# Cutting keys and queries into bf16 parts: one rounding on ScalarE, the remainder taken from the PSUM bank on VectorE

## The chip, the cores and the metric

One NeuronCore of a Trainium2 chip runs the whole layer. The metric is device microseconds of one execution; lower is better. The core has a TensorE (PE, matmuls into PSUM), a VectorE (DVE), a ScalarE (ACT), a GpSimd (POOL) and a SyncE (SP), which here does nothing but issue DMAs. Each engine works through its own list of instructions in order, and the engines meet at semaphores.

## The reference

The input x has 1024 rows of 256 floats. A layer norm is taken of it, then causal attention with 16 heads of 16 columns and a routed low-rank feed-forward, and both are added to x:

```python
xn = _layernorm(x)
Q = (xn @ Wq.T + bq).reshape(B, S, H, d_head) * scale      # scale = 16 ** -0.25
K = (xn @ Wk.T + bk).reshape(B, S, H, d_head) * scale
V = (xn @ Wv.T + bv).reshape(B, S, H, d_head)
scores = where(causal, einsum('bqhd,bkhd->bhqk', Q, K), -inf)
attn_out = softmax(scores) @ V, then @ Wo.T + bo
logits = xn @ Wr.T + br; e = argmax, w = max of softmax(logits)    # 8 experts
ffn_out = w * (xn @ A[e].T) @ B[e].T / 64
out = x + attn_out + ffn_out
```

## The kernel before, in words

**Keys and queries.** They are made in eight items `kq` 0 to 7: for each half c of the columns and each half j of the rows one item for k and one for q (line 104). An item is a product of 128 columns by 512 rows, six matmuls into one PSUM bank, of operands that were split into a high and a low half (`high_half` on ACT, line 640; `low_half` on DVE, line 714) so that two fp32r matmul operands carry the precision of fp32. From the bank the item is cut into three bf16 parts that add up to the fp32 value. ACT reads the bank twice (`keys_queries`, lines 610 and 612): once into `full` in fp32 and once into part 0 in bf16, both with bias and scale. DVE then does three instructions (`cut`, lines 723 to 725): the remainder `rest = full - part0`, part 1 as the bf16 of `rest`, and part 2 as `rest - part1`. SP writes the parts to DRAM (`to_scratch`, three DMAs) and fetches them back with heads stacked along the contraction axis (`to_stack`); a score is then one bf16 matmul over 96 rows.

**Fills and banks.** Everything that PE puts into a bank for the other engines outside the score loop is a "fill". The first 23 fills, `N_PRE` (lines 81 to 83: the transposed weights and x, `kq` 0 to 3, the router, the values), use four banks in turn; a fill waits until the fill four places earlier has been read (line 849). The other fills (lines 87 to 90: `kq` 4 to 7 and, for each 128 rows, `h`, `ht` and `y` of the feed-forward) share one bank, `misc`, with the transposes `m`, `turn`, `hT` and the output products `out`; each of them waits until the use before has been read (`free_misc`, line 970). Which engine's count frees a fill's bank is in `reader` (line 92). That of `kq` is ACT: the bank is free when line 612 has run, and `cut` needs only `full`.

**The score loop.** Eight units (4 heads by 512 query rows, line 51). For a unit PE makes exact score tiles (`mx`, line 967), from which DVE takes the row maxima (lines 792 and 794). `m` turns the negated maxima into rows (PE line 992, ACT line 619), and two small DMAs write them beside the queries (line 532). Only then may the unit's transposed scores (`st`, line 1037) run, with the maxima in the product; ACT takes the exponential (line 669), POOL hides the upper triangle of diagonal blocks (line 581), and PE weighs the values (`pv`, line 1051).

**The order.** PE's order is written out before the run by a planner (lines 115 to 254). It keeps a time for each engine and for `misc`, and it puts `mx` tiles and late fills where it believes that PE would wait otherwise. For a late `kq` it books 1150 on ACT and 1800 on DVE, and sets `misc` free 1800 before the booked end on DVE (lines 186 to 193). DVE's and SP's orders follow from PE's: the `cut` of a late `kq` comes at the next fill that is complete (line 277) or when an `mx` needs its stack (line 299), and `m` is put into SP's list where PE has it (line 309).

Of the kernel before, what the change touches and what calls it, by code (L numbers as in the profile page):

```python
# [17 lines left out]
F32 = mybir.dt.float32  # L18
# [6 lines left out]
P = 128  # L25
# [4 lines left out]
def layer_kernel(nc, X, Wq, bq, Wk, bk, Wv, bv, Wo, bo, A, B, Wr, br, out):  # L30
# [41 lines left out]
    for u, (g, j) in enumerate(units):  # L72
        for qb in range(HB * j, HB * j + HB):
            for h in range(G):
# [14 lines left out]
              ("y", 3), ("h", 6), ("ht", 5), ("y", 4), ("ht", 6), ("h", 7), ("y", 5), ("ht", 7), ("y", 6),  # L89
              ("y", 7)]  # L90
    SPLIT = ("wk", "wq", "wv", "x", "at")
    reader = {"wk": "dve", "wq": "dve", "x": "dve", "kq": "act", "wr": "act", "lt": "act", "lg": "dve", "wv": "dve",
              "at": "dve", "v": "dve", "bt": "act", "wo": "act", "h": "dve", "ht": "act", "y": "dve"}

    def read_by(i):
# [48 lines left out]
    def put(what, k):  # L144
# [13 lines left out]
        if what == "st":  # L158
            w = HALF - P * max(0, steps[k[0]][1] - HB * units[steps[k[0]][0]][1])
            exp_end[k] = engine("act", engine("pe", 0, 2 * w / 2.4) + 70, 120 + 2 * w / 1.2)  # L160
        elif what == "pv":
            u, kb = steps[k[0]]
            engine("pe", 0, 4 * (HALF - P * max(0, kb - HB * units[u][1])) / 2.2)
            if k[0] == last_step[u]:
                engine("act", now["pe"], 480)
        elif what == "mx":
            u, w = mx_tiles[k[0]][0], mx_tiles[k[0]][4]
            taken.append(engine("dve", engine("pe", 0, w / 2.4) + 70, 75 + w / 0.96))
            if k[0] + 1 == mx_end[u]:
                split_at[u] = engine("dve", 0, 450)  # L170
                rows_due.append(u)
        elif what == "m":
            now["misc"] = engine("act", engine("pe", 0, 220) + 70, 480)
            m_ready[k[0]] = now["misc"] + 2800
        elif what == "turn":
            now["misc"] = engine("dve", engine("pe", 0, 220) + 70, 600)
        elif what == "hT":
            now["misc"] = engine("act", engine("pe", 0, 220) + 70, 480)
        elif what == "out":
            now["misc"] = engine("dve", engine("pe", 0, 860) + 70, 600)  # L180
        elif what == "fill":
            kind, i = k[0]
            length = {"kq": 1290 // n_parts, "v": 1290, "h": 1290 // PARTS_OF["h"], "ht": 220, "y": 1720 // PARTS_OF["y"], "lt": 1100}.get(kind, 220)
            end = engine("pe", 0, length) + 70
            if kind in SPLIT or kind == "kq":
                end = engine("act", end, 1150 if kind == "kq" else 480)
                end = engine("dve", 0 if kind == "kq" and i > 3 else end, 1800 if kind == "kq" else 600)
                if kind == "kq":
                    stack_at[i] = end + 6000
            else:  # L190
                end = engine(reader[kind], end, 600 if reader[kind] == "dve" else 480)
            if at_fill[k[0]] >= N_PRE:
                now["misc"] = end - (1800 if kind == "kq" else 0)

    def between(start=None, by=0):

# [75 lines left out]
            dma_jobs.append(("get", gets_due.pop(0)))  # L272

    for w, k in pe_jobs:
        if w == "fill":
            what, i = k[0]
            if cuts_due:
# [34 lines left out]
    for w, k in pe_jobs:  # L312
        if w == "fill":
            if k[0] in split_fills:
                act_jobs.append(("high", k[0]))
                if k[0] == ("wq", 0):
                    act_jobs.append(("std", 1))
            elif reader[k[0][0]] == "act":
                act_jobs.append(("fill", k[0]))
            if k[0] == ("v", 2):  # L320
                act_jobs.append(("exp_router", 0))
# [9 lines left out]
    with ExitStack() as ctx:  # L331
# [40 lines left out]
        std = sb("std", [P, T])  # L372
        rstd = sb("rstd", [P, T])
        nmr = sb("nmr", [P, T])
        full = sb("full", [P, 2, HALF])
        rest = sb("rest", [P, 2, HALF])
        NPT = 3
        parts = sb("parts", [P, NPT, 3, HALF], BF16)
# [207 lines left out]
        def _(act):  # L586
# [14 lines left out]
            def keys_queries(i):  # L601
                w, c, j = kq_items[i]
                src = take(("kq", i))
                if i == 0:
                    act.wait_ge(s_bias, 1)
                if i >= 2:
                    act.wait_ge(s_parts, i - 1)
                if i >= NPT:
                    act.wait_ge(s_scr[i - NPT], 48)
                nc.scalar.activation(full[:, i % 2, :], src, ACT.Identity, bias=half_bias[w][:, c:c + 1],  # L610
                                     scale=SCALE)
                nc.scalar.activation(parts[:, i % NPT, 0, :], src, ACT.Identity,  # L612
                                     bias=half_bias[w][:, c:c + 1], scale=SCALE).then_inc(read_act, 1)

            def maximum_rows(u):
                act.wait_ge(m_turned, u + 1)
# [21 lines left out]
                    copy_fill(f, hmT[:, i % 2].rearrange("p c n -> p (c n)"))  # L638

            def high_half(f):  # L640
                nc.scalar.copy(halves(f)[0], take(f)).then_inc(s_high, 1)

            def router_exp(_):
                act.wait_ge(s_lm, 1)
# [32 lines left out]
        def _(dve):  # L677
# [36 lines left out]
            def low_half(f):  # L714
                high, low = halves(f)
                dve.wait_ge(s_high, split_fills.index(f) + 1)
                nc.vector.tensor_tensor(low, take(f), high.bitcast(F32), ALU.subtract).then_inc(read_dve, 1)  # L717

            def cut(i):

                slot = parts[:, i % NPT]
                dve.wait_ge(read_act, read_by(at_fill[("kq", i)])[1])
                link(nc.vector.tensor_tensor(rest[:, i % 2, :], full[:, i % 2, :], slot[:, 0, :], ALU.subtract))  # L723
                link(nc.vector.tensor_copy(slot[:, 1, :], rest[:, i % 2, :]))
                nc.vector.tensor_tensor(slot[:, 2, :], rest[:, i % 2, :], slot[:, 1, :], ALU.subtract)\
                  .then_inc(s_parts, 1)
# [360 lines left out]
```

## Time and profile before

| | |
|---|---|
| time, median of 2 runs | 222.94 us (221.82 and 224.06) |
| the profiled execution | 223.45 us; its span, first to last instruction, 221.6 us |
| busy: PE, DVE, ACT, POOL | 191.8, 153.5, 107.1, 32.3 us of the span |
| mean granted TensorE clock | 0.977 |

The profile describes the one profiled execution. A view by windows gives each engine's busy time in a stretch; the timeline gives instructions in order of time, neighbours of one kind merged, with the idle time before them and what ended it in square brackets; a granted clock of 1.00 is 2.4 GHz and 0.50 is 1.2 GHz. Three stretches have to be told apart: the start to about 38 us (norm, weights, the first 23 fills), a transition from 38 to about 72 us (first maxima, late `kq`), and the score loop.

### The profile page before, as it was taken

The numbers are of one execution on the slowest core, as the hardware profiler recorded it, in microseconds if no ns is written. First come the engines' busy times: TensorE is split into PE (matmuls) and PEld (weight loads), VectorE is DVE, ScalarE is ACT, GpSimd is POOL, SyncE is SP. The second block draws the span as 40 slices with busy tenths as digits, with TensorE's granted clock in tenths as the row PEclk, the third lists the DMA queues.
The fourth block names the chain that finished last, engine by engine and source line by source line (L and its number), as shares of the span: only waits on it lengthen the run. The fifth ranks groups of instructions, "written<-read, shape, count | busy, mean of one in ns | idle before, by whom it ended". The sixth has DMA issues, their size and how long they took to land.

```text
span 221.6 us, 3485 instructions
## 1 busy us (share of the span) xinstructions
PE 191.8 (87%) x1204; PEld 99.7 (45%) x1204; DVE 153.5 (69%) x459; ACT 107.1 (48%) x159; POOL 32.3 (15%) x62
## 2 busy tenths in 40 slices
PE   0286998776997988789999999999999999999954
PEld 0265696434553534434435542345434333564532
DVE  2687678996787689887787788878886876011312
ACT  0337464022553731029654567538564777467620
POOL 8119000000031220000013001210012002222400
PEclk9999999996799999999999999999999999999997
DMA  5790899968376460000000000000000000000202
GB/s 189 230 203 17 298 246 313 233 196 239 91 229 143 148 142 0 0 1 3 0 0 6 0 1 0 1 4 0 3 0 3 1 4 0 1 3 0 95 3 95
DMA packets 18275, 17.41 MB, mean 79 GB/s; under 512 B 3562, under 2 KB 17202, under 8 KB 18258
## 3 DMA queue, kind: packets, MB, share of 16 engines
q1 hardware_dynamic: 18258, 17.19, 27.5%
q8 instruction: 10, 0.16, 0.3%
q14 instruction: 7, 0.06, 0.1%
HBM read 9.71 MB, written 7.34 MB: 77 GB/s over the span
## 4 chain that ended last, share of the span: by engine, by line
PE 68%; DVE 18%; issue 4%; DMA 4%; ACT 2%; SPq 1%; POOLq 0%; POOL 0%; DVEq 0%
PE bank L1051 15%; PE bank L967 15%; PE st L1037 13%; PE bank L856 6%; DVE masked L794 6%; PE bank L951 6%; PE st L856 5%; PE bank L1022 3%; DVE pm L792 2%; DMA bias_q<-in_L_attn_bq 2%; DMA q_stack<-mrow 2%; PE bank L1000 2%; DVE xnT L717 1%; PE bank L862 1%; DVE hm L770 1%
## 5 line engine op out<-in xcount | busy, mean ns | idle before, releaser
L669 ACT ACTIVATE prob<-st 128x1024 f32<-128x1024 f32 (+3 forms) x96 | 73.6, 812 | 45.8 <-PE st L1037 45.8
L794 DVE CUSTOM_DVE_ANT_0 masked<-bank,causal 128x128 bf16<-128x128 f32 (+3 forms) x128 | 60.1, 485 | 9.9 <-PE bank L967 9.4
L967 PE MATMUL bank<-k_stack,q_stack 96*128 96x512 bf16 (+3 forms) x192 | 56.0, 338 | 8.7 <-DVE pm L794 5.4
L792 DVE TENSOR_REDUCE pm<-bank 128x1 f32<-128x512 f32 x64 | 44.1, 689 | 14.4 <-PE bank L967 13.6
L581 POOL TENSOR_SCALAR_AFFINE_SELECT prob<-prob 128x512 f32<-128x512 f32 x32 | 20.4, 637 | 168.2 <-ACT prob L669 168.2
L1037 PE MATMUL st<-q_stack,k_stack 98*128 98x512 bf16 (+3 forms) x192 | 42.9, 329 | 1.1 <-DMA q_stack<-mrow 1.1
L967 PEld LDWEIGHTS bank<-k_stack,q_stack 96*128 96x128 bf16 x192 | 16.2, 98 | 54.8 <-DVE pm L794 34.2
L1051 PE MATMUL bank<-prob,v_aug 128*32 128x512 f32 (+3 forms) x384 | 40.7, 498 | 0.2 <-POOL prob L581 0.2
L1037 PEld LDWEIGHTS st<-q_stack,k_stack 98*128 98x128 bf16 x192 | 17.3, 99 | 11.3 <-issue 1.5
L951 PE MATMUL bank<-b_T,hmT 128*128 128x256 f32 x64 | 17.0, 387 | 0.0
L856 PE MATMUL bank<-a_T,xnT 128*128 128x512 f32 x48 | 15.3, 437 | 0.0
L1051 PEld LDWEIGHTS bank<-prob,v_aug 128*32 128x32 f32 x384 | 7.7, 108 | 14.0 <-issue 12.0
L951 PEld LDWEIGHTS bank<-b_T,hmT 128*128 128x128 f32 x64 | 11.3, 190 | 3.2 <-ACT mrow L619 0.8
L592 ACT COPY hmT<-bank 128x512 f32<-128x512 f32 x8 | 4.8, 595 | 15.6 <-PE bank L862 15.6
L833 DVE TENSOR_TENSOR x_sb<-bank,x_sb 128x512 f32<-128x512 f32 x8 | 5.5, 691 | 9.3 <-PE bank L1022 9.2
L780 DVE SCALAR_TENSOR_TENSOR x_sb<-bank,wgt,x_sb 128x256 f32<-128x256 f32 x8 | 3.9, 483 | 10.9 <-PE bank L951 10.9
L794 DVE DVE_READ_ACCUMULATOR2_ANT pm<- 128x1 f32 x128 | 10.6, 83 | 0.0
L1022 PE MATMUL bank<-wo_T,headsT 128*128 128x256 f32 x32 | 9.7, 437 | 0.8 <-ACT headsT L660 0.8
L862 PE MATMUL st<-ident,prob 128*128 128x128 f32 x32 | 5.5, 313 | 5.1 <-DMA prob<-in_L_attn_Wk 5.1
L856 PEld LDWEIGHTS bank<-a_T,xnT 128*128 128x128 f32 x48 | 8.5, 190 | 2.3 <-issue 0.4
L619 ACT COPY mrow<-bank 8x512 bf16<-8x512 bf16 x8 | 4.6, 573 | 9.3 <-PE bank L992 9.3
L723 DVE TENSOR_TENSOR rest<-full,parts 128x512 f32<-128x512 f32 x8 | 6.0, 746 | 4.0 <-ACT parts L612 4.0
(98 smaller groups left out, 172.4 us busy)
## 6 DMA issues: line engine op xcount, KB each, us to landing
stack_scratch<-parts SPq DMA_DIRECT2D x8, 384.0 KB, 3.4
k_stack<-stack_scratch SPq DMA_DIRECT2D x4, 768.0 KB, 5.7
q_stack<-stack_scratch SPq DMA_DIRECT2D x4, 768.0 KB, 6.3
stack_scratch<-parts SPq DMA_DIRECT2D x8, 256.0 KB, 3.5
x_sb<-in_L_attn_X SPq DMA_DIRECT2D x2, 512.0 KB, 4.7
stack_scratch<-parts SPq DMA_DIRECT2D x8, 128.0 KB, 4.3
out_dram<-x_sb SPq DMA_DIRECT2D x4, 256.0 KB, 2.1
prob<-in_L_ffn_A SPq DMA_DIRECT2D x1, 512.0 KB, 6.5
```

The costliest lines, as they stand in the source:

```text
L581: nc.gpsimd.affine_select(out=seen, in_=seen, compare_op=ALU.is_ge, fill=0.0, base=0, pattern=[[0, G], [1, P]], channel_multiplier=-1)\
L669: nc.scalar.activation(prob[:, s % NP, 2 * hp:2 * hp + 2, 0:w], st[hp][:, :, 0:w], ACT.Exp)\
L723: link(nc.vector.tensor_tensor(rest[:, i % 2, :], full[:, i % 2, :], slot[:, 0, :], ALU.subtract))
L792: nc.vector.reduce_max(pm[:, u % 2, 0, h, b:b + 1], src[:, 0:w], AX.X).then_inc(mx_taken, 1)
L794: nc.vector.tensor_tensor_reduce(out=masked[:, i % 2, 0:w], in0=src[:, 0:w], in1=causal[:, HALF - w:HALF], scale=1.0, scalar=LOW, op0=ALU. ...
L856: last = nc.tensor.matmul(dst, stationary(a, k), moving(b, k), start=n == 0, stop=n == len(terms) - 1)
L862: last = nc.tensor.transpose(dst[:, k * n:k * n + n], src, ident[0:n, 0:n])
L951: last = nc.tensor.matmul(bank_of(at_fill[f])[:, 0:D], hmT[:, t % 2, q, :], b_T[:, q, :], start=q == 0, stop=q == ERC - 1)
L967: nc.tensor.matmul(mx_bank[i % 2][:, 0:w], stack["q"][0:KR, hh, qb * P:(qb + 1) * P], stack["k"][0:KR, hh, k0:k0 + w], start=True, stop=Tr ...
L1022: last = nc.tensor.matmul(out_bank(k)[:, b * D:(b + 1) * D], headsT[:, n % 2, q * P:(q + 1) * P], wo_T[:, c, :], start=True, stop=True)
L1037: last = nc.tensor.matmul(st[hp][:, h, 0:w], stack["k"][0:MR, hh, kb * P:(kb + 1) * P], stack["q"][0:MR, hh, q0:q0 + w], start=True, stop= ...
L1051: last = nc.tensor.matmul(acc_bank[h * VW:(h + 1) * VW, q0:HALF], v_aug[:, kb, g * G + h, :], prob[:, s % NP, h, 0:HALF - q0], start=kb == ...
```

## The change

ACT now reads a `kq` bank once: it writes part 0 alone, with the bias and without a scale. DVE's first instruction of `cut` reads the bank itself, adds the bias and subtracts part 0 in one `scalar_tensor_tensor`. So the bank is freed by DVE (`reader["kq"]` is "dve", and line 723's successor increments `read_dve`), and `full` is gone, together with ACT's wait on it. The scale is folded into the halves of Wk and Wq: ACT's copy becomes a `mul`, and DVE's subtraction a `scalar_tensor_tensor`. The planner books 600 for the ACT step and frees `misc` 1100 before DVE's booked end. And a `cut` that is due is put on DVE's list, and its DMAs on SP's, ahead of the next `m`, `turn`, `hT`, `out` or first part of a fill, since these are what waits for the bank.

```diff
-    reader = {... "kq": "act", ...}
+    reader = {... "kq": "dve", ...}
...
-                end = engine("act", end, 1150 if kind == "kq" else 480)
+                end = engine("act", end, 600 if kind == "kq" else 480)
...
-                now["misc"] = end - (1800 if kind == "kq" else 0)
+                now["misc"] = end - (1100 if kind == "kq" else 0)
...
     for w, k in pe_jobs:
+        if cuts_due and (w in ("m", "turn", "hT", "out") or (w == "part" and k[1] == 0)):
+            cut_now(cuts_due.pop())
+            get_all_but(1)
...
-            elif reader[k[0][0]] == "act":
+            elif reader[k[0][0]] == "act" or k[0][0] == "kq":
                 act_jobs.append(("fill", k[0]))
...
-        full = sb("full", [P, 2, HALF])
...
-                if i >= 2:
-                    act.wait_ge(s_parts, i - 1)
                 if i >= NPT:
                     act.wait_ge(s_scr[i - NPT], 48)
-                nc.scalar.activation(full[:, i % 2, :], src, ACT.Identity, bias=half_bias[w][:, c:c + 1],
-                                     scale=SCALE)
                 nc.scalar.activation(parts[:, i % NPT, 0, :], src, ACT.Identity,
-                                     bias=half_bias[w][:, c:c + 1], scale=SCALE).then_inc(read_act, 1)
+                                     bias=half_bias[w][:, c:c + 1]).then_inc(s_part1, 1)
...
             def high_half(f):
-                nc.scalar.copy(halves(f)[0], take(f)).then_inc(s_high, 1)
+                if f[0] in ("wk", "wq"):
+                    nc.scalar.mul(halves(f)[0], take(f), SCALE).then_inc(s_high, 1)
+                else:
+                    nc.scalar.copy(halves(f)[0], take(f)).then_inc(s_high, 1)
...
             def low_half(f):
...
+                if f[0] in ("wk", "wq"):
+                    nc.vector.scalar_tensor_tensor(low, take(f), SCALE, high.bitcast(F32), ALU.mult, ALU.subtract)\
+                      .then_inc(read_dve, 1)
...
             def cut(i):
                 slot = parts[:, i % NPT]
-                dve.wait_ge(read_act, read_by(at_fill[("kq", i)])[1])
-                link(nc.vector.tensor_tensor(rest[:, i % 2, :], full[:, i % 2, :], slot[:, 0, :], ALU.subtract))
+                w, c, j = kq_items[i]
+                dve.wait_ge(s_part1, i + 1)
+                nc.vector.scalar_tensor_tensor(rest[:, i % 2, :], take(("kq", i)), half_bias[w][:, c:c + 1], slot[:, 0, :],
+                                               ALU.add, ALU.subtract).then_inc(read_dve, 1)
+                dve.wait_ge(read_dve, read_by(at_fill[("kq", i)])[1])
                 link(nc.vector.tensor_copy(slot[:, 1, :], rest[:, i % 2, :]))
                 nc.vector.tensor_tensor(slot[:, 2, :], rest[:, i % 2, :], slot[:, 1, :], ALU.subtract)\
                   .then_inc(s_parts, 1)
```

## Rows read from the trace of the kernel before

**Rows 1.** Windows: stretch, length, busy time and instructions by engine, PEclk, DMA
```profile
24.00:36.00 12.00, 12.00 (x113) 10.48 (x113) 8.45 (x23) 7.18 (x12) 0.00 (x0) 1.00 1.02 279
36.00:45.00 9.00, 6.28 (x28) 3.48 (x26) 8.53 (x30) 1.27 (x2) 0.00 (x0) 1.00 0.92 245
50.00:55.00 5.00, 3.31 (x17) 1.98 (x17) 3.20 (x12) 1.41 (x3) 0.00 (x0) 0.69 0.82 231
110.00:130.00 20.00, 19.91 (x131) 9.55 (x130) 16.44 (x46) 10.58 (x16) 2.55 (x4) 1.00 0.01 2
```

**Rows 2.** Timeline of ACT around kq 0: start, duration, engine, line, instruction, tiles
```profile
16.60 0.69 ACT L610 ACTIVATE full<-st,half_bk 128x512 f32<-128x512 f32 x1 [2.89 <-PE st L856]
17.19 0.68 ACT L612 ACTIVATE parts<-st,half_bk 128x512 bf16<-128x512 f32 x1
```

**Rows 3.** Timeline of DVE from 17 to 23 us, the first cut and what stands behind it
```profile
17.90 1.14 DVE L723 TENSOR_TENSOR rest<-full,parts 128x512 f32<-128x512 f32 x1 [1.76 <-ACT parts L612]
...
19.95 1.09 DVE L725 TENSOR_TENSOR parts<-rest,parts 128x512 bf16<-128x512 f32 x1
20.97 1.27 DVE L717 TENSOR_TENSOR xnT<-st,xnT 128x512 fp32r<-128x512 f32 x2
```

**Rows 4.** Timeline of POOL and of PE in the same stretch
```profile
15.70 6.62 POOL L574 TENSOR_TENSOR x_sb<-x_sb,early 128x256 f32<-128x256 f32 x8 [9.52 <-DVE xn_sb L711]
...
18.08 1.64 PE L856 MATMUL st<-xnT,wq_T 128*128 128x512 f32 x6
...
22.39 1.63 PE L856 MATMUL st<-xnT,wk_T 128*128 128x512 f32 x6 [2.24 <-DVE xnT L717]
```

**Rows 5.** Lines by form: busy us and mean ns of DVE's instructions of these kinds
```profile
L780 DVE SCALAR_TENSOR_TENSOR x_sb<-bank,wgt,x_sb 128x256 f32<-128x256 f32 x8 | 3.9, 483 | 10.9 <-PE bank L951 10.9
L815 DVE TENSOR_TENSOR xn_sb<-bank,rsum 128x256 f32<-128x256 f32 x8 | 3.4, 425 | 0.3
L833 DVE TENSOR_TENSOR x_sb<-bank,x_sb 128x512 f32<-128x512 f32 x8 | 5.5, 691 | 9.3 <-PE bank L1022 9.2
```

**Rows 6.** What the line of the remainder took: min/median/max, from the view of line 723
```profile
L723 DVE TENSOR_TENSOR rest<-full,parts x8: 685/690/1137, 17.9 to 71.3; 128x512 f32<-128x512 f32 x8
```

**Rows 7.** Timelines of ACT, PE and DVE around kq 5 and the first row of maxima
```profile
49.56 0.68 ACT L612 ACTIVATE parts<-bank,half_bq 128x512 bf16<-128x512 f32 x1
50.72 0.57 ACT L619 COPY mrow<-bank 8x512 bf16<-8x512 bf16 x1 [0.48 <-PE bank L992]
...
50.30 0.39 PE L992 MATMUL bank<-ident_bf,mpart 128*8 128x128 bf16 x4 [0.72 <-ACT parts L612]
...
50.88 0.29 DVE L794 CUSTOM_DVE_ANT_0 masked<-bank,causal 128x128 bf16<-128x128 f32 x1 [0.97 <-PE bank L967]
51.10 0.69 DVE L723 TENSOR_TENSOR rest<-full,parts 128x512 f32<-128x512 f32 x1
```

**Rows 8.** Timelines: kq 4's ACT and DVE steps, PE's h 0
```profile
37.90 0.68 ACT L612 ACTIVATE parts<-bank,half_bk 128x512 bf16<-128x512 f32 x1
...
39.01 0.69 DVE L723 TENSOR_TENSOR rest<-full,parts 128x512 f32<-128x512 f32 x1
...
38.63 1.66 PE L856 MATMUL bank<-a_T,xnT 128*128 128x512 f32 x6
```

**Rows 9.** Windows: the first and last second at half clock between 52 and 58
```profile
52.00:53.00 1.00, 0.57 (x3) 0.09 (x1) 0.97 (x3) 0.59 (x1) 0.00 (x0) 0.50 0.94 181
57.00:58.00 1.00, 1.00 (x4) 0.47 (x4) 0.37 (x3) 0.69 (x2) 0.00 (x0) 0.50 0.05 18
```

**Rows 10.** Timeline of PE: a first score step and one that waited for its row
```profile
57.73 1.50 PE L1037 MATMUL st<-q_stack,k_stack 98*128 98x512 bf16 x4
71.51 1.04 PE L1037 MATMUL st<-q_stack,k_stack 98*128 98x512 bf16 x4 [1.13 <-DMA q_stack<-mrow]
```

**Rows 11.** Timeline of DVE at half clock: its longest waits for PE's tiles
```profile
54.94 0.42 DVE L794 CUSTOM_DVE_ANT_0 masked<-bank,causal 128x256 bf16<-128x256 f32 x1 [0.71 <-PE bank L967]
...
57.66 0.56 DVE L794 CUSTOM_DVE_ANT_0 masked<-bank,causal 128x384 bf16<-128x384 f32 x1 [0.63 <-PE bank L967]
```

More of the change, by code:

```diff
@@ L91, in layer_kernel @@
     SPLIT = ("wk", "wq", "wv", "x", "at")
-    reader = {"wk": "dve", "wq": "dve", "x": "dve", "kq": "act", "wr": "act", "lt": "act", "lg": "dve", "wv": "dve",
+    reader = {"wk": "dve", "wq": "dve", "x": "dve", "kq": "dve", "wr": "act", "lt": "act", "lg": "dve", "wv": "dve",
               "at": "dve", "v": "dve", "bt": "act", "wo": "act", "h": "dve", "ht": "act", "y": "dve"}
@@ L716, in low_half @@
                 dve.wait_ge(s_high, split_fills.index(f) + 1)
-                nc.vector.tensor_tensor(low, take(f), high.bitcast(F32), ALU.subtract).then_inc(read_dve, 1)
+                if f[0] in ("wk", "wq"):
+                    nc.vector.scalar_tensor_tensor(low, take(f), SCALE, high.bitcast(F32), ALU.mult, ALU.subtract)\
+                      .then_inc(read_dve, 1)
+                else:
+                    nc.vector.tensor_tensor(low, take(f), high.bitcast(F32), ALU.subtract).then_inc(read_dve, 1)
             def cut(i):
                 slot = parts[:, i % NPT]
-                dve.wait_ge(read_act, read_by(at_fill[("kq", i)])[1])
-                link(nc.vector.tensor_tensor(rest[:, i % 2, :], full[:, i % 2, :], slot[:, 0, :], ALU.subtract))
+                w, c, j = kq_items[i]
[3 more added lines that the diff above has]
+                dve.wait_ge(read_dve, read_by(at_fill[("kq", i)])[1])
                 link(nc.vector.tensor_copy(slot[:, 1, :], rest[:, i % 2, :]))
```

## The prediction

> **What bounds the kernel now.** I read the busy shares by engine, then the windows by stage, then the timelines of ACT, DVE, PE and SP up to 80 us with their waits, and last the groups by form for prices. The windows show three regimes [rows 1]. From 24 to 36 us PE is busy for the whole 12.00 us: the fills run back to back, so whatever lets this block start earlier moves all of it. From 36 to 45 us DVE is the busy one, 8.53 of 9.00 us, and PE has only 6.28; from 50 to 55 us neither is full (PE 3.31 of 5.00, DVE 3.20). In the score loop PE sets the pace again, 19.91 of 20.00 us in the window shown. The work of the score loop is not touched by the change, so a microsecond won before it should arrive at the end, and one that is lost as well.
>
> What starts the block at 24 us is a chain through the first cut. PE finishes `kq` 0, ACT reads it at 16.60 and again at 17.19 [rows 2], DVE cuts it from 17.90 on, and the two low halves of x that stand behind the cut start only at 20.97 [rows 3]. PE sits idle for 2.24 us on them and begins `kq` 2 at 22.39 [rows 4]. Both ACT reads and all three instructions of this cut lie on that chain. POOL runs eight additions on x from 15.70 to 22.32 [rows 4]; inside that time the remainder took 1.14 us, while the fastest of the eight took 0.685 and the middle one 0.690 [rows 3, 6]. The low halves of x ran inside it too and took 1.27 us for two, about their usual 0.64 each [rows 3]: one of their inputs comes from PSUM.
>
> **The change part by part.**
>
> *One ACT read less.* Line 612 starts 0.59 us after line 610 (17.19 - 16.60) [rows 2]. For `kq` 0 this comes off the chain: **-0.59 us**. For the other seven items nothing is won directly: in the window from 36 to 45 us ACT is busy for 1.27 of 9.00 us [rows 1].
>
> *The remainder from the bank.* No row shows this instruction at 512 columns. At 256 columns a `scalar_tensor_tensor` with a per-partition scalar and one input in PSUM took 0.483, a `tensor_tensor` with one input in PSUM 0.425; at 512 the latter took 0.691 [rows 5]. So I take 0.691 + (0.483 - 0.425) = 0.75 us. For `kq` 0 the old price is the slowed 1.14, and the new instruction has one SBUF tensor, like the low halves that were not slowed: 1.14 - 0.75 = **-0.39 us**. The bounds are 0 (it is slowed all the same) and 1.14 - 0.69 = -0.45. For the other items it costs 0.06 more than 0.69, seven times in DVE's list: 0.4 us in all, of which most lies in waits of DVE. The Trainium skill (VectorE: DVE Perf Modes, The TRN2 errata) charges an instruction of DVE 62 cycles more for a PSUM source than for an SBUF source, which speaks against this edit; by that estimate the sum below would shrink by 0.06 us. The trace disagrees: 0.691 from the bank against 0.690 from SBUF at the same 512 columns [rows 5, 6].
>
> *Scale in the weights.* ACT's `mul` in place of a copy, and DVE's subtraction with an immediate: the number of instructions stays. DVE's low half of Wk is on the way to `kq` 0; its price is between 0 and 0.06 us more (the step just taken). I take 0.
>
> *The bank is freed by DVE.* For `kq` 0, PE's `kq` 1 needs the bank. It began at 18.08; now the first step of the cut ends at 17.90 - 0.59 + 0.75 = 18.06, so it stays, and 1.64 us later there is still room before `kq` 2 would start at about 21.4 [rows 4]. That hides it; without that idle time it would cost nothing more than 0.1. For `kq` 1 to 3, PE has the three other banks to fill before it comes back to theirs, and DVE reads each within the time of those fills if it keeps up as before; I take 0. So the first stretch yields -0.59 - 0.39 = **-0.98 us**, and PE, full from there on, carries it to 36 us.
>
> *Late items.* Before, the bank was free when ACT ended: for `kq` 4 at 38.58, and `h` 0 began at 38.63. DVE's cut started at 39.01, because tiles stood ahead of it; with 0.69 for its first step the bank would be free 1.12 us later [rows 8]. What hides that is the planner, whose order I followed from the booking rules (for order only, not for times): `misc` now counts as busy 700 longer, so tile 4 goes ahead of `h` 0, DVE has a tile and two steps of the cut to do while PE works on `h` 0, and DVE, the bound there, does not idle. I take 0; without that cover it costs up to 1.12.
>
> *Kq 5 and the first row of maxima.* Before, `m` 0 stood behind `kq` 5 and began at 50.30, after ACT's second read; tile 19 stood behind `m` 0, and DVE idled 0.97 us for it with a cut on its list behind that tile [rows 7]. By the same hand-made order, `ht` 0 now takes the slot and `m` 0 comes before `kq` 5; if it does not, the cut is put ahead of `m` and fills DVE's gap. Either way that idle time should go: **-0.97 us**, with bounds of 0 and -0.97. SP's list is the danger: if `kq` 5 stays first, its three scratch DMAs stand ahead of the row's two, and the row that gates the first `st` (57.73 [rows 10]) lands later. Tiles and `ht` 1 that were finished before that `st` must then still be done by PE, so I do not count any more than the gap.
>
> Sum: -0.98 - 0.97 = -1.95. The profiled execution took 223.45 us around a span of 221.6, so 223.45 - 1.95 = 221.5. The median of the two timed runs, 222.94, lies 0.5 below the profiled time; by it the sum gives 221.0. I name **221.3 us**, between the two.
>
> **The rivals.**
>
> *A: the stretch at half clock disappears (219.5 us).* In six rows from 52 to 58 us the granted clock is 0.50, 1.2 GHz [rows 9], after a stretch in which PE was busy for only 6.28 of 9.00 us [rows 1]. DVE waited for PE's tiles three times in it, 0.71 + 0.61 + 0.63 = 1.95 us; the first and last are shown [rows 11]. If `h` 0 and the tiles interleave so that PE keeps busy, this goes: 221.5 - 1.95 = 219.5. Against it: PE still waits for DVE there, and more so with a bank that DVE frees. The Trainium skill (TensorE: Matmul & The Clock Gate, Part 1) also ties the lower level to a PE that was idle just before.
>
> *B: a second stretch at half clock (224.7 us).* Should PE idle later too, six more microseconds at 1.2 GHz, now where PE is the bound, cost half their length: 221.5 + 3.2 = 224.7. For it: the bank of `kq` 6 and 7 is held longer, and PE already waits there (1.13 us for a row [rows 10]).
>
> *C: slower, the held bank decides (225.1 us).* If the planner's order doesn't cover the holds, PE or DVE pays for `kq` 4 and 5: 1.12 us as above, and for `kq` 5 from ACT's end at 50.24 to 51.10 + 0.69 = 51.79, 1.55 us [rows 7, 8]. Sum 2.67; with the start's gain 223.45 - 0.98 + 2.67 = 225.1. It decides once the holds cost more than 0.98 in all. Against it: at 38 to 50 us DVE sets the pace, not PE.
>
> *D: hidden anyway (223 us).* The first `st` and the fifth wait for rows that come by DMA [rows 10]. If SP's longer list delays the first row by as much as the start won, only noise is left: 222.5 to 223.5.
>
> **How the numbers follow.** Forecast (220.5 to 222.5) 0.47; A 0.17; D 0.15; C 0.09; B 0.07; 0.05 for the reshuffled order of the score loop in either direction. The range 218.9 to 224.0 leaves out most of B and C and the lower edge of A. Over 2% is about what a measurement of this kernel can tell from no change, 4.5 us: faster than 218.5 needs A and all of the sum (0.09); slower than 227.4 needs C and B at once (0.03); within 2% 0.88.
>
> **What would show it.** In the profile of after: DVE's first remainder near 17.3 us at about 0.75, `kq` 2 on PE near 21.4 and the first tile on DVE near 37.0 (each 1 us earlier) bear out the first part; a remainder over 1 us refutes the step on POOL. `h` 0 on PE with a tile ahead of it, and `m` 0 ahead of `kq` 5, bear out the order; an idle PE in front of `h` 0 with DVE idle behind it shows C. The granted clock between 45 and 75 us shows A or B. If the first `st` starts over 2 us earlier and the end does not, the work was only moved behind it, and the sum of the second part is wrong.

## The result and the profile after

The changed kernel takes 226.10 us in the median (11 runs, 223.38 to 227.87) where the kernel before takes 223.42 beside it (10 runs): a ratio of **1.0172 [1.0119, 1.0225]**, slower. 221.3 us was predicted, in a range that ends at 224.0. The ratio, here and in all that follows, compares only executions within 1.5% of the fastest of their kernel, the medians are of all of them, and the profiles of e7, e9 and e10 below are of executions beyond these 1.5%. The profiled execution of after took 226.54 us around a span of 223.9. TensorE is busy for 194.9 us in place of 191.8; VectorE for 153.2 (153.5), ScalarE for 102.8 (107.1); the mean granted clock is 0.977 in both.

The timeline of after around `kq` 0 (start, duration, engine, line, instruction; in brackets the idle time before and what ended it) answers to [rows 2 to 4]:

```profile
16.21 0.69 ACT L610 ACTIVATE parts<-st,half_bk 128x512 bf16<-128x512 f32 x1 [2.88 <-PE st L864]
...
16.93 0.75 DVE L729 SCALAR_TENSOR_TENSOR rest<-st,half_bk,parts 128x512 f32<-128x512 f32 x1 [1.18 <-ACT parts L610]
17.71 0.66 DVE L732 CAST parts<-rest 128x512 bf16<-128x512 f32 x1
18.41 1.10 DVE L733 TENSOR_TENSOR parts<-rest,parts 128x512 bf16<-128x512 f32 x1
19.43 1.27 DVE L722 TENSOR_TENSOR xnT<-st,xnT 128x512 fp32r<-128x512 f32 x2
...
20.86 1.62 PE L864 MATMUL st<-xnT,wk_T 128*128 128x512 f32 x6 [0.27 <-DVE xnT L722]
```

The start does what was forecast. One read of ScalarE is gone, the remainder takes 0.75 and not 1.14, and `kq` 2 begins at 20.86 in place of 22.39. Of these 1.53 us, 0.38 are a `kq` 0 that began earlier (13.28 against 13.66); from the start of `kq` 0 to that of `kq` 2 it is 7.58 us against 8.73, **1.15 less**. VectorE's first tile starts at 36.45 in place of 37.97, so there all of the 1.53 has arrived.

The timelines of PE and SP of after from 36 to 69 us answer to [rows 7, 8, 10]:

```profile
36.80 0.44 PE L975 MATMUL bank<-k_stack,q_stack 96*128 96x128 bf16 x2 [0.49 <-DVE pm L802]
...
38.89 0.73 PE L864 MATMUL bank<-a_T,xnT 128*128 128x512 f32 x2 [1.19 <-DVE rest L729]
...
48.93 0.39 PE L1000 MATMUL bank<-ident_bf,mpart 128*8 128x128 bf16 x4 [0.56 <-ACT hmT L594]
...
50.18 1.19 PE L864 MATMUL bank<-xnT,wq_T 128*128 128x512 f32 x2
...
54.57 1.02 PE L1045 MATMUL st<-q_stack,k_stack 98*128 98x512 bf16 x4
...
63.55 0.39 PE L1000 MATMUL bank<-ident_bf,mpart 128*8 128x128 bf16 x4 [1.33 <-DVE rest L729]
...
68.72 1.04 PE L1045 MATMUL st<-q_stack,k_stack 98*128 98x512 bf16 x4 [1.06 <-DMA q_stack<-mrow]
...
64.72 1.56 SPq L521 DMA_DIRECT2D stack_scratch<-parts  x3
66.33 1.24 SPq L534 DMA_DIRECT2D q_stack<-mrow  x2
```

`m` 0 (48.93) now stands ahead of `kq` 5 (50.18), as the hand-made order had it, and the first `st` starts at 54.57 where it was 57.73, 3.16 us earlier. PE waits for VectorE's remainder, 1.19 us in front of `h` 0 and 1.33 in front of `m` 1. On SP's list item 6's three scratch DMAs stand ahead of unit 1's row, and that unit's `st` waits 1.06 us for the row. Windows of after, the first two answering to [rows 1], the others to [rows 9]:

```profile
36.00:45.00 9.00, 6.55 (x25) 2.96 (x23) 7.58 (x30) 0.69 (x1) 0.00 (x0) 0.81 1.00 238
50.00:55.00 5.00, 4.79 (x16) 2.44 (x16) 3.52 (x17) 0.69 (x1) 0.00 (x0) 0.68 0.38 81
...
40.00:41.00 1.00, 1.00 (x5) 0.48 (x4) 0.71 (x5) 0.00 (x0) 0.00 (x0) 0.50 1.12 235
...
50.00:51.00 1.00, 1.00 (x4) 0.57 (x3) 0.72 (x6) 0.00 (x0) 0.00 (x0) 0.50 1.16 246
```

The stretch at half clock did not vanish. It fell apart into two, 39.6 to 43.0 and 49.8 to 53.2, as long together as the one before.

Where the time went is seen in windows whose edges are the first `st` of unit 2, the first `st` of unit 7 and the last transposes. Of before:

```profile
98.38:202.54 104.16, 102.78 (x686) 45.31 (x686) 74.14 (x228) 64.77 (x88) 12.66 (x20) 1.00 0.01 2
202.54:212.22 9.68, 8.67 (x79) 4.26 (x76) 2.07 (x4) 6.72 (x11) 2.63 (x5) 1.00 0.16 56
```

Of after:

```profile
95.33:204.36 109.03, 107.11 (x702) 48.02 (x702) 75.63 (x233) 64.96 (x88) 12.61 (x20) 1.00 0.01 2
204.36:214.03 9.67, 8.67 (x78) 4.25 (x76) 2.07 (x4) 6.72 (x11) 2.62 (x5) 1.00 0.16 54
```

Unit 2 starts 3.05 us earlier and unit 7 starts 1.82 later. In between PE does 16 matmuls more (702 against 686), is busy for 4.33 us more and needs 4.87 more, all at full clock. By the two lists of PE these 16 are `y` 2 (8 matmuls), `h` 5 (6) and two `mx` tiles, which stood ahead of unit 2 before; nothing else crosses that point. PE's timeline has the eight of `y` 2 and the six of `h` 5 in before, ahead of 98.38:

```profile
91.52 1.53 PE L951 MATMUL bank<-b_T,hmT 128*128 128x256 f32 x6
93.16 0.65 PE L951 MATMUL bank<-b_T,hmT 128*128 128x256 f32 x2
...
95.71 1.19 PE L856 MATMUL bank<-a_T,xnT 128*128 128x512 f32 x4
97.00 0.72 PE L856 MATMUL bank<-a_T,xnT 128*128 128x512 f32 x2
```

In after `y` 2 begins behind 95.33, inside unit 2 (four such pairs up to 103 us):

```profile
100.16 0.60 PE L959 MATMUL bank<-b_T,hmT 128*128 128x256 f32 x2
```

Ahead of unit 2 PE had waits to fill (23.51 us busy of 26.87 from unit 1 to unit 2 in before); behind it, it has almost none (102.78 of 104.16). The sum to the last transposes: -0.38 (`kq` 0 began earlier) - 1.15 (start) - 1.51 (`kq` 2 to unit 2: 74.48 against 75.99) + 4.87 - 0.01 = +1.82; the rows say 214.03 - 212.22 = +1.81. The span is 2.3 us longer; the other 0.49 lie behind these transposes, where the last output products took 3.65 us in place of 3.22, and that is not explained.

### The profile page after: what moved, and what is told of

Same layout as the page of the kernel before. It is cut to its first block, busy times and chain, and to the rows that moved or that the text cites. A ratio compares the mean times of both kernels' runs of the same rounds, so it can differ in the third digit from the quotient of the medians.

```text
span 223.9 us, 3484 instructions
## 1 busy us (share of the span) xinstructions
PE 194.9 (87%) x1204; PEld 100.0 (45%) x1204; DVE 153.2 (68%) x459; ACT 102.8 (46%) x151; POOL 31.8 (14%) x62
## 4 chain that ended last, share of the span: by engine, by line
PE 68%; DVE 18%; issue 5%; ACT 3%; DMA 2%; SPq 1%; POOLq 0%; POOL 0%; ACTq 0%; DVEq 0%
PE bank L975 15%; PE bank L1059 15%; PE st L1045 12%; PE bank L864 7%; PE bank L959 6%; DVE masked L802 5%; PE st L864 5%; DVE pm L800 3%; PE bank L1030 3%; PE bank L1008 2%; DVE rest L729 2%; DMA x_sb<-in_L_attn_X 2%; PE bank L870 1%; DVE stats L696 1%; DVE hm L778 1%
## 5 line engine op out<-in xcount | busy, mean ns | idle before, releaser
L975 PE MATMUL bank<-k_stack,q_stack 96*128 96x512 bf16 (+3 forms) x192 | 56.7, 340 | 8.0 <-DVE pm L802 3.8
L1045 PEld LDWEIGHTS st<-q_stack,k_stack 98*128 98x128 bf16 x192 | 16.8, 98 | 12.6 <-ACT prob L670 2.4
L864 PE MATMUL bank<-a_T,xnT 128*128 128x512 f32 x48 | 16.9, 464 | 1.3 <-DVE rest L729 1.2
L959 PE MATMUL bank<-b_T,hmT 128*128 128x256 f32 x64 | 17.5, 387 | 0.0
L1030 PE MATMUL bank<-wo_T,headsT 128*128 128x256 f32 x32 | 10.2, 455 | 1.1 <-ACT headsT L661 0.8
L1030 PEld LDWEIGHTS bank<-wo_T,headsT 128*128 128x128 f32 x32 | 6.7, 222 | 3.3 <-issue 1.4
```

The costliest lines, as they stand in the source:

```text
L864: last = nc.tensor.matmul(dst, stationary(a, k), moving(b, k), start=n == 0, stop=n == len(terms) - 1)
L959: last = nc.tensor.matmul(bank_of(at_fill[f])[:, 0:D], hmT[:, t % 2, q, :], b_T[:, q, :], start=q == 0, stop=q == ERC - 1)
L975: nc.tensor.matmul(mx_bank[i % 2][:, 0:w], stack["q"][0:KR, hh, qb * P:(qb + 1) * P], stack["k"][0:KR, hh, k0:k0 + w], start=True, stop=Tr ...
L1030: last = nc.tensor.matmul(out_bank(k)[:, b * D:(b + 1) * D], headsT[:, n % 2, q * P:(q + 1) * P], wo_T[:, c, :], start=True, stop=True)
L1045: last = nc.tensor.matmul(st[hp][:, h, 0:w], stack["k"][0:MR, hh, kb * P:(kb + 1) * P], stack["q"][0:MR, hh, q0:q0 + w], start=True, stop= ...
```

## The experiments

All numbers in one place. The ratio is to the kernel before, run beside it on the same chip; the two lengths come from PE's timeline of each profile: from the first matmul of `kq` 0 to that of `kq` 2, and from the first `st` of unit 2 to that of unit 7. Under * the first product itself took 1.6 us in place of 2.9, which makes the first length 1.4 shorter.

| kernel | ratio [95%] | kq 0 to 2 | unit 2 to 7 |
|---|---|---|---|
| before | 1 | 8.73 | 104.16 |
| after | 1.0172 [1.0119, 1.0225] | 7.58 | 109.03 |
| e1_early_only | 1.0013 [0.9971, 1.0056] | 7.59 | 104.16 |
| e2_late_only | 1.0197 [1.0127, 1.0267] | 8.72 | 108.98 |
| e3_order_only | 1.0263 [1.0187, 1.0339] | 8.73 | 109.01 |
| e5_row_first | 1.0052 [0.9995, 1.0108] | 6.22* | 108.97 |
| e6_order_row_first | 1.0121 [1.0067, 1.0174] | 7.36* | 109.04 |
| e7_cut_ahead | 1.0096 [1.0049, 1.0144] | 8.72 | 104.17 |
| e4_old_booking | 0.9993 [0.9956, 1.0030] | 6.21* | 104.16 |
| e4r_old_booking_row_first | 1.0117 [1.0054, 1.0180] | 7.59 | 104.15 |
| e11_numbers_only | 1.0254 [1.0164, 1.0344] | 8.74 | 109.04 |
| e8_two_reads | one execution | 8.29 | 104.15 |
| e9_pool_later | 1.0068 [1.0007, 1.0130] | 7.46 | 104.16 |
| e10_best | 0.9973 [0.9905, 1.0041] | 6.94 | 104.15 |
| e12_best_row_get | 1.0004 [0.9959, 1.0049] | 6.94 | 104.15 |
| e13_row_get | 0.9980 [0.9938, 1.0021] | 8.73 | 104.16 |
| e14_pool_row_get | **0.9934 [0.9895, 0.9974]** | 7.45 | 104.16 |
| e15_new_row_get | 0.9997 [0.9956, 1.0039] | 7.59 | 104.16 |
| e16_new_rows_first | 0.9988 [0.9948, 1.0029] | 6.22* | 104.15 |

**Which part loses.** Three kernels take the change apart. e1 has the new arithmetic for `kq` 0 to 3 alone, and the planner's numbers and lists of before:

```diff
+    BANK = [0, 1, 2, 3]
+
+    def reader_of(f):
+        return ("dve" if f[1] in BANK else "act") if f[0] == "kq" else reader[f[0]]
...
```

`BANK` names the items that are cut from the bank; the others go through `full`.

> Items 0 to 3 are cut the new way (one ACT read, remainder from the bank, bank freed by DVE); items 4 to 7 the old way (two ACT reads into full and part 0, bank freed by ACT), and the planner's bookings and all orders are those of the kernel before. Scale stays in the weights. Theory 'late holds' (the loss of the changed kernel lies wholly in the late items): the 1.5 us that the start won in the trace reach the end, ratio to before 0.993, about 1.5 us less. Rival 'given back anyway' (the transition is paced by DVE or by the row DMAs, so a start that is 1.5 us earlier is lost there): ratio 1.000.

e2 is the other half, `BANK = [4, 5, 6, 7]`, with after's planner numbers and rule:

> The reverse: items 0 to 3 the old way, items 4 to 7 the new way, with the planner's bookings and orders of the changed kernel. Theory 'late holds': the changed kernel's loss without its gain at the start, so 1.017 + 0.007 = ratio 1.024 to before. Rival 'the loss is in the early items or in the folded scale': ratio 1.00 to 1.01.

e3 has `BANK = []`: every item goes through `full` with two reads of ScalarE, which also frees the bank, but the planner's numbers and the rule on cuts are those of after:

> All eight items the old way (two ACT reads, bank freed by ACT), but PE's, DVE's and SP's orders are those of the changed kernel. It separates the order from the holds. Theory 'order': the reshuffled order alone costs what the late items cost, ratio 1.02 to before. Theory 'holds': with the bank freed by ACT again, PE no longer waits for DVE's remainder, ratio 0.995 to 1.005.

Measured: 1.0013, 1.0197 and 1.0263. e3 has none of the arithmetic and none of the longer hold of the bank, and loses most. So the held bank (rival C) is not the loss; the order is. The last column says the same of every kernel: 109.0 us with after's list of PE, 104.16 with that of before, whatever the arithmetic.

**What of the order.** e4 is after with the planner's two numbers put back, whereby PE's list becomes that of before:

```diff
-                end = engine("act", end, 600 if kind == "kq" else 480)
+                end = engine("act", end, 1150 if kind == "kq" else 480)
...
-                now["misc"] = end - (1100 if kind == "kq" else 0)
+                now["misc"] = end - (1800 if kind == "kq" else 0)
```

> The changed kernel with the planner's two bookings as before (1150 on ACT, bank free 1800 before DVE's end), so that PE's order is that of the kernel before; the new arithmetic, the bank freed by DVE and the rule that a cut goes ahead of what waits for the bank all stay. SP then has item 5's scratch DMAs ahead of the first row of maxima (and no longer item 6's ahead of the second). Theory 'order': PE's reshuffled order and the second row behind item 6 cost the changed kernel its time, so the gain at the start shows again: ratio to before 0.995 to 1.000. Theory 'holds': PE still waits for DVE's remainder in front of h 0, m 0 and h 2, ratio 1.005 to 1.015.

e11 is the reverse: the kernel before with the two numbers changed, and neither the arithmetic nor the rule on cuts.

> The kernel before with the two numbers of the planner changed and nothing else (600 for ScalarE's step, misc free 1100 before VectorE's end). TensorE's list is then that of the changed kernel instruction for instruction; the arithmetic, the engine that frees the bank and the rule that puts cuts forward are those of before. Theory (the order alone loses): from the start of unit 2 to the end about 118.7 us in place of 113.8, unit 2 starts 1 to 2 us earlier than 75.99, ratio 1.010 to 1.026. Rival (the order loses only together with the bank that VectorE frees or with the rule on cuts): 113.8 us and a ratio of 0.998 to 1.004.

Measured: 0.9993 and 1.0254. The same windows, first of e11, then of e4:

```profile
100.34:209.38 109.04, 107.12 (x702) 48.03 (x702) 75.64 (x233) 64.95 (x88) 12.61 (x20) 1.00 0.01 2
```

```profile
95.00:199.16 104.16, 102.78 (x686) 45.30 (x686) 74.11 (x228) 64.74 (x88) 12.61 (x20) 1.00 0.01 2
```

Two numbers of the planner move 16 matmuls and with them 4.88 us. That unit 2 would start earlier in e11 missed: in its profile it starts 78.41 us after `kq` 2 (75.99 before), with three stretches at half clock ahead of it and not one; so e11 loses another 2.42 us there. e4 has all of the new arithmetic and loses nothing. With 1800 alone put back, the planner writes the same lists of PE, VectorE and SP as for e4, so 1100 is the number that does it.

**SP's list.** e5 is after with the row's two DMAs ahead of the scratch DMAs of an item that is cut in front of `m`:

```diff
-            cut_now(cuts_due.pop())
+            cut_now(cuts_due.pop(), w == "m")
...
```

With `w == "m"` the item's scratch DMAs go behind this `m` on SP's list; the lines that do it are left out here.

> The changed kernel with one thing moved: where a cut is put ahead of a row of maxima, DVE still cuts first, but SP issues the row's two DMAs ahead of the three scratch DMAs of the item. PE's and DVE's orders are those of the changed kernel. Theory 'SP queue' (the second row waited 1.7 us behind item 6's scratch DMAs): the fifth score step starts 1 to 1.7 us earlier, ratio to before about 1.010 in place of 1.017. Rival 'holds on PE and DVE alone': ratio stays 1.017.

e6 does the same to e3, e4r to e4; e7 is the kernel before with the rule alone (item 5's scratch DMAs ahead of unit 0's row).

> All items cut the old way (two ACT reads, bank freed by ACT) with PE's and DVE's orders of the changed kernel, but SP issues the row ahead of item 6's scratch DMAs. Against the run with the order alone (ratio 1.026) it prices the SP queue: theory 'SP queue' says 1.2% less, as with the new arithmetic, so about 1.013; what then remains above 1.00 is PE's order by itself. Rival: PE's order is all, ratio stays near 1.026.

> As the run before, with the row's two DMAs ahead of the item's three scratch DMAs on SP, so that PE's and SP's orders are both those of the kernel before. What is left of the change is the arithmetic and the bank freed by DVE. Theory 'order and SP queue': ratio 0.992 to 0.997, the gain of 1 us at the start and nothing lost. Theory 'holds': the holds eat the gain, ratio 1.000 to 1.010.

> The kernel before, all as it was, except for the new rule that a due cut goes ahead of m (and of the first part of a fill): DVE cuts item 5 ahead of tile 19, and SP has item 5's three scratch DMAs ahead of the first row of maxima. My prediction counted 0.97 us for the filled gap on DVE. Theory 'filled gap': ratio 0.996. Theory 'SP queue': the first row lands 1.5 to 2 us later and the first score step waits for it, ratio 1.003 to 1.008. If the row had slack enough, 1.000.

Measured: 1.0172 becomes 1.0052 (e5), and 1.0263 becomes 1.0121 (e6), 1.2 and 1.4% less: with after's order the times put about half of what is lost there down to the place of the row. In the profiles its wait in front of unit 1's `st` goes with it, which was 2.72 us in e3 and 1.06 in after:

```profile
69.94 1.35 PE L1062 MATMUL st<-q_stack,k_stack 98*128 98x512 bf16 x4 [2.72 <-DMA q_stack<-mrow]
```

For e3 and e6 the wait covers most of the difference. For after and e5 it does not, and e5's profile shows no gain by unit 2, which starts 75.03 us after `kq` 2 (74.48 in after) behind a stretch at half clock from 91.2 to 94.6. With before's order the place of the row wins nothing (e4r 1.0117 against 0.9993, above what either of its two theories said; why it is slower stays open), and the rule alone costs 1.0096. In e7 the gap of 0.97 us that the rule was to fill [rows 7] bought nothing either: unit 1's `st` waits longer for its row than before (1.13 [rows 10]), and in the one execution that was profiled (226.92 us, median 224.45) a stretch at half clock follows, in which PE is busy throughout. Timeline and window of e7:

```profile
71.96 1.35 PE L1040 MATMUL st<-q_stack,k_stack 98*128 98x512 bf16 x4 [2.64 <-DMA q_stack<-mrow]
```

```profile
72.00:73.00 1.00, 1.00 (x4) 0.27 (x4) 0.07 (x1) 0.40 (x1) 0.00 (x0) 0.78 0.11 36
75.00:76.00 1.00, 1.00 (x4) 0.81 (x3) 0.00 (x0) 0.00 (x0) 0.25 (x1) 0.52 0.11 36
```

**The terms of the start.** e8 is e4 with a second read of the bank by ScalarE for `kq` 0 to 3, into a tensor that nobody uses:

```diff
+                if i < 4:
+                    nc.scalar.activation(full[:, i % 2, :], src, ACT.Identity, bias=half_bias[w][:, c:c + 1])
                 nc.scalar.activation(parts[:, i % NPT, 0, :], src, ACT.Identity,
```

> The new arithmetic with the two bookings of before, and for kq 0 to 3 ScalarE reads the bank once more into a tensor that nobody uses, ahead of part 0. It prices the read alone. Theory (the read lies on the chain through the first cut and costs 0.59 us there): from the start of kq 0 on TensorE to the start of kq 2 the kernel with the old bookings took 6.21 us with a first product of 1.63 us, and the changed kernel 7.58 with one of 2.90; this one should take 0.59 more at the same length of the first product, 6.80 or 8.17. Rival (the gain of the start comes from the remainder alone, the read is hidden): unchanged, 6.21 or 7.58.

e9 is the kernel before with one wait on GpSimd, ahead of its eight additions:

```diff
             pool.wait_ge(s_xn, T)
+            pool.wait_ge(s_parts, 4)
```

> The kernel before with one wait more: GpSimd's eight additions on x start only when the first four cuts are done. Theory (the additions slow the first cut, which VectorE does at 1.14, 0.85 and 1.09 us where others take 0.69, 0.43 and 0.69): the three take 0.69, 0.43 and 0.69, and from kq 0 to kq 2 it takes 8.73 - 0.45 - 0.42 - 0.40 = 7.46 us (at a first product of 2.90); the time falls by about 1.3 us, ratio 0.994. Rival (the first cut is slow for another reason, such as the DMAs that run there): the three stay at 1.14, 0.85 and 1.09, 8.73 us, ratio 1.000.

e8's first cut on ScalarE and VectorE:

```profile
16.74 0.69 ACT L612 ACTIVATE full<-st,half_bk 128x512 f32<-128x512 f32 x1 [2.88 <-PE st L867]
17.33 0.68 ACT L613 ACTIVATE parts<-st,half_bk 128x512 bf16<-128x512 f32 x1
...
18.04 0.75 DVE L732 SCALAR_TENSOR_TENSOR rest<-st,half_bk,parts 128x512 f32<-128x512 f32 x1 [1.76 <-ACT parts L613]
18.83 0.77 DVE L735 CAST parts<-rest 128x512 bf16<-128x512 f32 x1
```

The remainder starts 18.04 - 13.81 = 4.23 us after `kq` 0, in after 16.93 - 13.28 = 3.65: the read costs 0.58. The whole is 8.29 where 8.17 was written, since the cast took 0.77 and not 0.66. e9's first cut:

```profile
17.56 0.69 DVE L724 TENSOR_TENSOR rest<-full,parts 128x512 f32<-128x512 f32 x1 [1.76 <-ACT parts L613]
18.29 0.43 DVE L725 CAST parts<-rest 128x512 bf16<-128x512 f32 x1
18.75 0.69 DVE L726 TENSOR_TENSOR parts<-rest,parts 128x512 bf16<-128x512 f32 x1
```

0.69, 0.43 and 0.69 where it was 1.14, 0.85 and 1.09: GpSimd's additions were the whole slowdown, and 7.46 us is the number that was written. The Trainium skill (SBUF — State Buffer, Who interferes with whom) says that an instruction of VectorE with two SBUF inputs contends with a GpSimd instruction that reads SBUF, and one with at most one SBUF input, outside the two-port modes, does not. The traces agree: beside the additions the remainder out of `full` took 1.14, the one out of the bank 0.75.

But e9's time did not fall, it rose (1.0068, with an interval that begins at 1.0007). e10 joins that wait to e4:

> The new arithmetic with the two bookings of before (1150 and 1800, so TensorE's order is that of before) and GpSimd's additions held back until the first four cuts are done. Theory (start gain of the new arithmetic 1.15 us, and what GpSimd still slows in its first cut, 0.66 - 0.43 + 1.10 - 0.69 = 0.64 us, add up, and the order loses nothing): 6.94 us from kq 0 to kq 2 at a first product of 2.90, about 1.8 us less time than before, ratio 0.992. Rival (the time won at the start waits later for rows or copies): 6.94 us too, but a ratio of 0.999 to 1.000, as with the old bookings alone.

Measured: 6.94 us as written, and a ratio of 0.9973, between the two theories, with an interval that holds both. In e9 at least, time is won at the start and does not arrive.

**Where the start's time goes.** The timelines of SP and PE of e9's profiled execution (226.06 us, median 225.38):

```profile
65.26 0.33 SPq L525 DMA_DIRECT2D k_stack<-stack_scratch  x1
65.63 1.21 SPq L532 DMA_DIRECT2D q_stack<-mrow  x2
...
71.08 1.89 PE L1038 MATMUL st<-q_stack,k_stack 98*128 98x512 bf16 x4 [2.27 <-DMA q_stack<-mrow]
```

Unit 1's row is issued 0.37 us behind the 768 KB fetch of item 6 into the stack, and its `st` starts 5.82 us after that fetch was issued. In before it is 71.51 - 65.58 = 5.93, with the row issued only at 66.75 [rows 10 show the `st`]; in e7 71.96 - 66.03 = 5.93. An earlier row gains nothing there: it waits for the fetch. The Trainium skill (DMA: Bandwidth & Descriptors, Queues, rings and completion order) says that the descriptors on a DMA engine are consumed in ring order; the traces agree: in the seven profiles in which this `st` waited for a row behind the fetch (before, e1, e4, e4r, e7, e8, e9) it starts 5.8 to 6.3 us after the fetch was issued, although the row was issued from 0.37 to 1.64 us behind it. So on SP's list the row was put ahead of the fetch:

```diff
-            dma_jobs.append(("m", k[0]))
+            at = len(dma_jobs) - (dma_jobs[-1] == ("get", 6))
+            dma_jobs.insert(at, ("m", k[0]))
```

e13 is the kernel before with this edit, e14 is e9 with it, e12 is e10 with it.

> The kernel before with one edit: on SyncE's list unit 1's row stands ahead of the fetch of item 6. Theory (the row waits behind the fetch): the wait of 1.13 us in front of unit 1's first score goes, the row lands 2 to 3 us after its issue in place of 4.8, ratio 0.993 to 0.997. Rival (the row's own way takes that long, or the fetch, now later, holds up the tiles behind it): no less time, 0.999 to 1.005.

> The kernel before with GpSimd's additions after the first four cuts and unit 1's row ahead of the fetch of item 6. With the additions alone the ratio was 1.0068 although kq 2 started 1.27 us earlier. Theory (the row behind the fetch turned that into a wait of 2.27 us and a stretch at half clock): both go, 7.46 us from kq 0 to kq 2 and a ratio of 0.987 to 0.995. Rival (the earlier start costs clock whatever the row does): 1.000 to 1.007 again.

> The new arithmetic, the two bookings of before, GpSimd's additions after the first four cuts, and on SyncE's list the two DMAs of unit 1's row ahead of the fetch of item 6 into the stack. Theory (the row travels behind the 768 KB of the fetch and so lands 5.9 us after the fetch is issued, whenever it was ready; that swallows the start's gain): unit 1's first score waits for no row, and the start's 1.8 us arrive, ratio 0.985 to 0.993. Rival (the clock takes it back by itself): the wait goes too, but the stretches at half clock come elsewhere, ratio 0.996 to 1.000, like the same kernel with the fetch first (0.9973).

SP and PE of e14:

```profile
65.73 1.21 SPq L533 DMA_DIRECT2D q_stack<-mrow  x2
66.98 0.44 SPq L526 DMA_DIRECT2D k_stack<-stack_scratch  x1
...
69.17 1.03 PE L1039 MATMUL st<-q_stack,k_stack 98*128 98x512 bf16 x4
```

No wait for the row is left in the three: `st` starts 3.4 to 3.5 us after the row is issued. e14 is **0.9934 [0.9895, 0.9974]** where e9 without the edit was 1.0068, so there the row took the start's gain with it; it is the one kernel here whose interval lies below 1. How e9's loss divides between the wait and the half clock behind it is not shown. e13 alone is 0.9980, between the two theories, and its interval reaches 1. With the new arithmetic e12 is 1.0004, beside e10's 0.9973, and nearer the rival's number; in e10's profile the fetch was issued 2.93 us ahead of the row and unit 1's `st` did not wait for it, so there was nothing to win. Two more were to set the arithmetic by itself against e13: e15 is e4 with the edit, e16 is e15 with unit 0's row first as well. Contrary to what was written ahead of e16, only the lists of PE, ACT and SP are then those of e13. VectorE's still has the rule's order, the cut of `kq` 5 ahead of tile 19, as in e4, e4r, e7, e8, e10, e12 and e15.

> The new arithmetic with the two bookings of before and unit 1's row ahead of item 6's fetch; item 5's three scratch DMAs still stand ahead of unit 0's row. Theory (the start's 1.15 us arrive now, and unit 0's row has time to spare): 7.58 us from kq 0 to kq 2 at a first product of 2.90, no wait in front of unit 1's first score, ratio 0.990 to 0.995. Rival (the start runs ahead of the transfers, and TensorE waits at the first tiles in place of the cut): 7.58 us too, ratio 0.997 to 1.001.

> As the last, with unit 0's row ahead of item 5's scratch DMAs too, so that every list has the order of the kernel before with unit 1's row ahead of the fetch (0.998); only the arithmetic and the engine that frees the bank differ. Theory: the start's 1.15 us (0.5%) come on top of that kernel, ratio 0.990 to 0.995. Rival (holds of the bank by VectorE in the transition take the start's gain): 7.58 us at the start and a ratio of 0.996 to 1.002.

Measured: 0.9997 and 0.9988, the rivals' numbers; beside e13's 0.9980 the new arithmetic together with the rule's place for that cut is worth nothing that these intervals show. e16 is also e4r with unit 1's row ahead of the fetch, and there the edit shows: 0.9988 in place of 1.0117, though the wait that it takes away was only 0.52 us in e4r's profile. PE's `h` 0 in e16 and in e13:

```profile
36.81 1.67 PE L876 MATMUL bank<-a_T,xnT 128*128 128x512 f32 x6 [1.06 <-DVE rest L741]
```

```profile
38.15 1.66 PE L857 MATMUL bank<-a_T,xnT 128*128 128x512 f32 x6
```

With before's list of PE a bank that VectorE frees makes PE wait 1.05 or 1.06 us in front of `h` 0, in e4, e4r, e8, e10, e12, e15 and e16 alike; none of the kernels with that list in which ScalarE frees it waits there. About what the start wins is idle again at 37 us. But this wait alone does not take the gain: in four of the seven the first `st` comes 34.2 to 36.3 us after `kq` 2 (35.34 before), while in e10, e12 and e15 it comes after 39.3, 37.6 and 38.4. These three have a stretch at half clock around `h` 0, from 37.5 to 47.7, 38.9 to 45.7 and 39.2 to 46.0; in the other four the clock first falls behind 49.9. Windows of e10 around the start of its stretch:

```profile
37.00:38.00 1.00, 0.49 (x2) 0.19 (x2) 0.89 (x9) 0.00 (x0) 0.00 (x0) 0.75 0.74 210
38.00:39.00 1.00, 0.21 (x1) 0.21 (x2) 0.96 (x4) 0.00 (x0) 0.00 (x0) 0.50 1.08 255
```

In e16 the gain is still there at the first `st`, 35.32 us after `kq` 2 (35.35 in e13), and 0.9 us are lost from there to unit 2 (39.90 against 39.01). And e1, which has the start's 1.14 us, before's four lists and no such wait, is 1.0013 [0.9971, 1.0056]: with the whole gain it would be 0.995, which lies below that interval. In its one profile 0.89 us of the 1.14 are still there at unit 7 (187.98 us after `kq` 0, 188.87 before). So the gain of the arithmetic shows in profiles and not in times, and why stays open.

## Why the prediction was wrong, point by point

**The start: right in both terms, with a third one missing.** Forecast -0.59 - 0.39 = -0.98 us, measured -1.15. The read is 0.58 (e8), the remainder 1.14 - 0.75 = 0.39, as written; the cast that follows it gave 0.19 more (0.85 to 0.66), which was not foreseen. That GpSimd slows the cut is shown by e9. The price of 0.75 us for a remainder from the bank, put together from two shapes, came out to the hundredth.

**"PE, full from there on, carries it to 36 us": right for VectorE's first tile, and it did not help.** That tile is 1.52 us earlier; PE itself gave back 0.55 on the way and begins `kq` 4 at 34.68 in place of 35.66, after a wait of 0.36 us for the transfer into `q_stack`. The time won at the start has to pass the transition, and that is not bound by PE: it is bound by the tiles that VectorE takes, by SP's list and by the transfers behind it. "A microsecond won before it should arrive at the end" was the sentence of the first part that failed, and so did what it rests on, that "the work of the score loop is not touched by the change": e9 won 1.27 us at the start and lost time, and after has 16 matmuls more in that loop.

**"Late items ... I take 0": the step that failed.** The order itself was followed rightly up to the first `st`: a tile ahead of `h` 0, and `ht` 0 and `m` 0 ahead of `kq` 5, are in after's timeline. But I asked of it only whether it covers the holds of `kq` 4 and 5, and stopped at the first `st`. The reshuffle went on behind it and put 16 matmuls into units 2 to 6, where PE has almost no idle time [rows 1]: +4.87 us there against 1.51 won ahead of unit 2. The prediction named what this looks like ("if the first `st` starts over 2 us earlier and the end does not, the work was only moved behind it") and gave it no rival of its own, only 0.05 "in either direction". The hold was not covered either, PE waits 1.19 us for it (the 1.12 of rival C), but e3 shows that it is not what loses.

**"Kq 5 and the first row: -0.97": wrong by its whole size.** `m` 0 did come first. VectorE then waits in front of four tiles between 49.5 and 53.1 us, 0.56 + 0.28 + 0.57 + 0.64 us: the gap was spread, not closed. The danger named for SP's list came true one unit later, with item 6's DMAs ahead of unit 1's row: a wait of 1.06 us, and 1.2% by the time of e5.

**The rivals.** A (the half clock goes) fell; its stretch only broke in two. B (a second stretch, where PE is the bound) is not in after's profile, but later stretches are in those of e2, e3, e5, e7, e8, e9 and e11; B's sum takes 3.2 for half of six microseconds, which is 3.0, and a stretch of 3.4 us in e7 cost 1.5. C had the right sign and a close number (225.1) with the wrong cause. D (hidden anyway) describes the times of e1, e4, e12, e15 and e16 better than my forecast does.

## What to carry to other kernels

Where an order comes from a planner, its numbers are part of the kernel. Before you change one, list what lies ahead of and behind the point from which the bound engine is full, and price every piece of work that crosses it. Here 16 matmuls crossed, and they cost more than the whole edit could win. And a gain at the start is worth what the next stage lets through: follow it to the next row that comes by DMA and see what stands ahead of it on the queue.

## What was not expected of the hardware

The first `kq` product, the same six matmuls, took 2.90 us in most profiles and 1.61 to 1.63 in four (e4, e5, e6, e16). The difference of 1.3 us is more than the change's whole gain at the start, so starts were compared at equal first products. The windows from 13.5 to 16 us give a granted clock of 1.00 in both cases, with two or three matmuls in half a microsecond in before and four in e4. How often the short one comes in the executions without a profile is not known; 1.3 us is 0.6%, so it may also lie in ratios that differ by no more than that.

A stretch at half clock costs what the stage makes of it. From the first `st` of unit 1 to that of unit 2, with before's list of PE, it takes 26.84 to 26.87 us at full clock in six kernels (before, e1, e4, e4r, e13, e14) and 27.15 to 27.19 in four (e10, e12, e15, e16), 28.4 where a stretch of 3.4 us lies in it (e7, e8), and 29.64 in e9, where 6.1 us of one do (71.1 to 77.2).
